# The copies of the k product out of PSUM go from ScalarE to VectorE

### Which function is being tuned?

```python
def _feature_map(x, rf):
    proj = jnp.einsum('bhnd,fd->bhnf', x, rf) / jnp.sqrt(jnp.float32(64))
    norm = jnp.linalg.norm(x, axis=-1, keepdims=True)
    return jnp.exp(proj - norm)

def attn(x, w_qkv, w_out, b_out, random_features):
    ...                                   # q, k, v = split(x @ w_qkv.T)
    q_prime = _feature_map(q, random_features)
    k_prime = _feature_map(k, random_features)
    kv = jnp.einsum('bhnf,bhnd->bhfd', k_prime, v)
    normalizer = jnp.einsum('bhnf,bhf->bhn', q_prime, k_prime.sum(axis=2))
    out = jnp.einsum('bhnf,bhfd->bhnd', q_prime, kv) / (normalizer[..., None] + 1e-06)
    return out.transpose(0, 2, 1, 3).reshape(b, n, 1024) @ w_out.T + b_out

x = x + attn(layernorm(x), ...)
x = x + relu(layernorm(x) @ W1 + b1) @ W2 + b2
```

### Which lines change?

The copies of the k product's results from PSUM to `k_c` are issued on VectorE (`tensor_copy`) and no longer on ScalarE (`copy`). Those of the q product stay where they are. The list of semaphores for SyncE's transfers is cut from 14 to 12; the transfers go around it in turn, and one waits for the last that used the same semaphore. There are 27 such transfers.

```diff
-                          "sp": [f"ds{i}" for i in range(14)]}
+                          "sp": [f"ds{i}" for i in range(12)]}
...
-        def p1_qk_prod(c, wgt, wk_, dst, dstk, ukf=None):
+        def p1_qk_prod(c, wgt, wk_, dst, dstk, ukf=None, evac="act"):
...
-                P.emit("act", lambda s, o=dst[:, j * C1:(j + 1) * C1], i=po: s.copy(out=o, in_=i),
-                       reads=[pk], writes=[dstk + str(j)])
+                if evac == "act":
+                    P.emit("act", lambda s, o=dst[:, j * C1:(j + 1) * C1], i=po: s.copy(out=o, in_=i),
+                           reads=[pk], writes=[dstk + str(j)])
+                else:
+                    P.emit("dve", lambda v, o=dst[:, j * C1:(j + 1) * C1], i=po: v.tensor_copy(out=o, in_=i),
+                           reads=[pk], writes=[dstk + str(j)])
...
-            p1_qk_prod(c, wkb, "wk", k_c, "k_c")
+            p1_qk_prod(c, wkb, "wk", k_c, "k_c", evac="dve")
```

### Where does the old version spend its time?

How to read it: one execution, slowest core, us unless ns; L and a number is a source line. 1 busy time by engine, 2 the same in 40 slices (tenths; PEclk the granted TensorE clock), 3 DMA queues, 4 the chain that set the end, 5 groups by cost and what they waited for, 6 DMA issues and landing times.

```text
span 897.6 us, 10164 instructions; the slowest of 8 cores (893.2 to 897.6 us)
## 1 busy us (share of the span) xinstructions
PE 798.6 (89%) x3816; PEld 359.6 (40%) x3888; DVE 268.2 (30%) x325; ACT 241.5 (27%) x353; POOL 24.4 (3%) x34
## 2 busy tenths in 40 slices
PE   3787997997997568769899999999999999999997
PEld 1233443443434213223344444444444444444443
DVE  4053233233112366665632203022030211302113
ACT  1226236236235333333331020201202012030110
POOL 3000000000000000000000000000000000000000
PEclk9886997996997858797999999999999999999999
DMA  9991000000000293453300032500416005062204
GB/s 130 153 163 28 1 1 1 1 1 1 1 1 1 49 186 49 108 125 47 94 1 1 1 55 40 93 1 1 69 26 93 1 1 84 11 94 107 82 29 159
DMA packets 34384, 46.92 MB, mean 52 GB/s; under 512 B 1552, under 2 KB 26128, under 8 KB 34336
## 3 DMA queue, kind: packets, MB, share of 16 engines
q0 software_dynamic: 23280, 29.46, 22.3%
q1 hardware_dynamic: 11056, 16.80, 6.1%
HBM read 67.33 MB, written 8.39 MB: 84 GB/s over the span
## 4 chain that ended last, share of the span: by engine, by line
PE 80%; DMA 6%; ACT 6%; issue 4%; DVE 3%; ACTq 0%; DVEq 0%; POOLq 0%; SPq 0%
PE PB L190 27%; PE PC L190 19%; PE PD L190 17%; PE PA L190 17%; DMA xin<-xT 6%; ACT qt_sb L314 2%; DVE KV_sb L493 1%; DVE kpre L350 1%; ACT kp_c L359 0%; ACT v_c L374 0%; DVE x_sb L588 0%; DVE KV_sb L500 0%; ACT Rsb L617 0%; ACT rnq L335 0%; ACT nrmk L326 0%
## 5 line engine op out<-in xcount | busy, mean ns | idle before, releaser
L190 PE MATMUL PA<-u_sb,qt_sb 128*128 128x512 bf16 x503 | 115.3, 379 | 0.6
L190 PE MATMUL PD<-woutT_bf,qt_sb 128*128 128x512 bf16 x503 | 115.3, 379 | 0.6
L190 PE MATMUL PC<-woutT_bf,qt_sb 128*128 128x512 bf16 x501 | 114.8, 379 | 0.5
L190 PE MATMUL PB<-u_sb,qt_sb 128*128 128x512 bf16 x499 | 114.6, 379 | 0.5
L701 ACT ACTIVATE woutT_bf<-PA,b_sb 128x1024 bf16<-128x1024 f32 x32 | 35.6, 1113 | 266.1 <-PE PA L190 266.1
L731 DVE TENSOR_TENSOR x_sb<-x_sb,PC 128x1024 f32<-128x1024 f32 x24 | 29.3, 1222 | 201.0 <-PE PC L190 196.6
L190 PEld LDWEIGHTS PC<-woutT_bf,qt_sb 128*128 128x128 bf16 x512 | 50.2, 98 | 60.3
L190 PEld LDWEIGHTS PD<-woutT_bf,qt_sb 128*128 128x128 bf16 x512 | 50.2, 98 | 60.3
L190 PEld LDWEIGHTS PA<-u_sb,qt_sb 128*128 128x128 bf16 x512 | 50.1, 98 | 60.5
L190 PEld LDWEIGHTS PB<-u_sb,qt_sb 128*128 128x128 bf16 x512 | 50.0, 98 | 60.5
L190 PE MATMUL PB<-u,wq_bf 128*128 128x512 bf16 x249 | 57.8, 392 | 4.6 <-DVE u L455 4.2
(11 more groups left out here) (120 smaller groups left out, 644.5 us busy)
## 6 DMA issues: line engine op xcount, KB each, us to landing
qt_sb<-w POOLq DMA_DIRECT2D x16, 1024.0 KB, 10.7
xin<-xT SPq DMA_DIRECT2D x8, 1024.0 KB, 10.8
outT<-ostg SPq DMA_DIRECT2D x16, 512.0 KB, 2.7
xin<-xT POOLq DMA_DIRECT2D x3, 1024.0 KB, 37.0
wq_bf<-wqkvT POOLq DMA_DIRECT2D x2, 1024.0 KB, 18.1
wk_bf<-wqkvT POOLq DMA_DIRECT2D x2, 1024.0 KB, 30.3
wv_bf<-wqkvT POOLq DMA_DIRECT2D x1, 2048.0 KB, 40.1
woutT_bf<-woutT POOLq DMA_DIRECT2D x1, 2048.0 KB, 25.4
```

The lines of the kernel that those rows point to most:

```text
L190: ins = t.matmul(oa, lh, rh, start=st, stop=sp)
```

### How fast was the old version?

| what | before |
|---|---|
| median of two runs | 899.41 us (899.32 to 899.5) |
| the profiled execution's own time | 899.11 us |
| its span, slowest core (2) | 897.6 us |
| spans of the eight cores | 893.2 to 897.6 us |
| mean granted TensorE clock | 0.929 to 0.935 |
| PE busy | 798.6 us (89%), 3816 matmuls |
| DVE busy | 268.2 us (30%) |
| ACT busy | 241.5 us (27%) |
| the 32 copies to `k_c`, on ACT | 585 ns each at the median |
| chain of waits that ended last | PE 80%, DMA 6%, ACT 6%, issue 4%, DVE 3% |

### Faster or slower?

Run time went up by 1.4%.

| what | before | after |
|---|---|---|
| median | 899.41 us | 911.78 us |
| ratio, 95% interval | | 1.0142 [1.013, 1.0155] |
| span of the slowest core | 897.6 us | 909.6 us (core 0) |
| spans of the eight cores | 893.2 to 897.6 us | 906.6 to 909.6 us |
| DVE busy | 268.2 us | 289.8 us |

What follows compares the result with a forecast made beforehand. TensorE was taken to bound the kernel where the change acts, waiting in the k product for PB. 899.4 plus delays of 3.0, 3.1 and 3.0 us in chunks 1, 0 and 2 gave 908.5 us, range 902 to 915.

Steps and rivals of the forecast that it cites:

- The copy of group 0 waits behind the layernorm, and TensorE behind the copy.: k product, group 2 waiting for its half of PB: 3.0 us late in chunks 1 and 2, 3.1 in chunk 0.
- Afterwards VectorE keeps up.: Rest of each k product: one copy of 0.7 us per group of 1.73 us keeps up, with VectorE idle.
- Nothing is won for it.: ScalarE's side: the copies of 0.58 us taken from it were made while waiting for TensorE, so no gain.
- The two semaphores fewer do nothing.: SyncE's transfers: two DMA slots fewer touch loads and stores whose earlier ones are long done, so no change.
- The delay isn't caught up: After the k product: squares of k wait for row-norm matmuls, everything behind hangs on TensorE's order, so the delay stays.
- the v product's start gets out of half clock: v product after sparse stretches: shifted stalls may bring full clock, up to 2.7 us a chunk back, time about 900.
- the way to end not slower: v product's start moving from half to full clock, up to 2.7 us a chunk; no chance of its own given.
- The sum, 899.4 + 3.0 + 3.1 + 3.0 = 908.5.: Whole kernel: time before plus TensorE's delays in the k products of chunks 1, 0 and 2; chunk 3 has none.
- a new stall's effect on the clock: TensorE after a new stall: clock could be lowered for a few microseconds, widening the range upwards; not in the sum.

### Why the prediction held, and the term that it left out

The kernel took 911.78 us, 12.4 us more than the 899.41 before. The main cause is the place of two copies per chunk in VectorE's queue: they stand behind the next chunk's layernorm, and TensorE waits for them, 4.28 us in chunk 0 on the mean of the cores (1.16 before) and 2.88 us in each of chunks 1 and 2 (none before). About 9 us of the 12.4 are these waits, and 3 to 4 us are matmuls that ran at half clock (1.2 GHz) behind them. With all 32 copies left on VectorE and only the long layernorm pieces emitted later, the kernel took 899.24 us, 0.9989 times the kernel before (interval 0.9979 to 0.9998).

- *The copy of group 0 waits behind the layernorm, and TensorE behind the copy.* Right. TensorE went on 3.04 us late in chunks 1 and 2, where 3.0 was forecast from the end of VectorE's multiplication and an estimated copy of 0.7 us; the copy took 0.69. In chunk 0 the wait grew by 3.12 us on the mean, where 3.1 was forecast; that it met this figure so closely is partly luck, since the forecast was read from one core and the growth was 2.1 to 4.2 us by core. With only the first two copies of each product put back on ScalarE the kernel took 901.16 us, where the kernel before had 900.06 beside it.
- *Afterwards VectorE keeps up.* Right: from its fourth copy of a product on it was idle for about 1.0 us before each, with TensorE at full clock. With six of eight copies on VectorE the kernel was 1.4 us behind the kernel before (0.6 to 2.3), with all eight there and the layernorm pieces later it was about 1 us ahead, so a cost of the copies as such isn't shown.
- *Nothing is won for it.* Right but for half a us: ScalarE shed 18.5 us of work, but its copies had been made while it waited for TensorE. The stretch from the end of the k product to the v product became 0.3 us shorter in chunk 0 and 0.2 in chunk 1, for a reason that isn't shown.
- *The two semaphores fewer do nothing.* Right: alone they gave 1.0005 times the time before, with an interval of 0.9995 to 1.0015.
- *The delay isn't caught up, and perhaps the v product's start gets out of half clock and gives up to 2.7 us a chunk back.* The delay wasn't caught up. The v product's start was the way to end not slower, and it gave almost nothing: the first 16 matmuls of the four v products took 22.1 us together, 22.5 before.
- *The sum, 899.4 + 3.0 + 3.1 + 3.0 = 908.5.* This is the step that was short, by 3.3 us. It priced only the idle time, and put a new stall's effect on the clock, "a few microseconds", into the range instead of the sum. The clock term was 3.9 us on the mean of the cores: after the wait of chunk 0 and after one of the two others, on every core, TensorE ran at half clock for a stretch, and 48 matmuls took 12.0 to 13.3 us instead of 10.52. With the waits filled by matmuls whose results nobody reads, those 48 took 10.52 us in every chunk and the kernel 909.21 us, which is the ground for 9 us of waiting and 3 to 4 us of clock. In chunk 0 the two terms aren't independent: wait and 48 matmuls add up to 17.1 us on six of the eight cores, whether the wait was 3.77 or 5.09 us.

The Trainium skill, page "TensorE: Matmul & The Clock Gate", section "HAM oscillation — how this bites in real kernels", says that TensorE can fall back to half clock when it waits between bursts of matmuls, so that the next burst begins slow. The trace agrees in chunk 0: on core 0 the granted clock was 1.00 up to the wait, 0.50 for the 5.5 us after it, and 1.00 again. By that rule the sum should have held such a term for the longest wait at least, which the forecast itself put at 1.24 + 3.1 = 4.3 us. The page ties its rule to waits that are long enough, and does not say that a wait of 2.88 us is followed by half clock in one chunk and not in another, as it was here on every core.

The Trainium skill's page "VectorE: DVE Perf Modes", section "Why PSUM operands drop a tier", says that a float32 operand in PSUM keeps VectorE to its base rate. The trace agrees as far as it goes: 690 ns for this copy of 128x512 out of PSUM, 425 ns for a square of the same size in bf16 that stays out of PSUM, which is another operation. It wasn't the cause, since the kernel with all copies at that price lost nothing.

### What carries over to other kernels?

Before a copy out of PSUM is moved to the less busy engine, look at what that engine has queued ahead of it at the moment at which its PSUM half is wanted again, and not at the busy shares: here an engine with 30% of busy time made TensorE go on about 3 us later in each of three places. If the work must move, move the long pieces that nobody waits for behind it; that took all of the loss away. Price a new TensorE wait at more than its length: here three waits that cost 9.2 us brought 3.9 us of half clock with them.

### What did the runs show of the hardware that was not expected?

The clock's answer to a wait wasn't the same at each place. The same wait of 2.88 us was followed by half clock in exactly one of chunks 1 and 2 on every core, and which one differed between cores; why isn't shown. In chunk 0, where the waits were 3.8 to 5.1 us, half clock followed on all of them, while the waits of 0.4 to 2.0 us that were there before the change were followed by none. And a longer wait was not always dearer: on six of the eight cores the wait of chunk 0 and the 48 matmuls behind it took 17.1 us together, though the waits differed by up to 1.3 us. Adding 40 matmuls whose results nobody reads saved about 3.5 us; emitting the long layernorm pieces later, which took the waits away, saved over 12.
